# A routed vision-transformer layer: three dense blocks instead of two, tiles begun one pair earlier, clean-up per tile

## The diff under test

Blocks 4, 5 and 6 are dense, blocks 0 to 3 routed: 1792 tokens, 21 tiles in 11 pairs (before 25 in 13). Pairs of tiles begin at pair 7 of the last attention, so six begin in it. The table is made in block 5. The columns and choices of the first dense block are turned and copied inside the last attention, at pairs 4 to 6. The mask products use all 128 rows; for that POOL clears `hot_t` once, and `take_hot(0)` waits for it. `take_pair` makes the result of a tile pair finite with five more DVE operations, and the scatter waits for them. Four chunks of the first dense block come directly behind the last attention. The final part runs over the routed columns (0 to 15), blocks 4 and 5 together (16 to 23), and block 6, in this order; the routed ones have no clean-up, and the squares are DVE's.

```diff
-ROUND_BLOCKS = [range(0, 5)]
-DENSE = range(5, NB)
+ROUND_BLOCKS = [range(0, 4)]
+DENSE = range(4, NB)
-ENDS = [PARTS[0]] + [slice(j * GW, (j + 1) * GW) for j in DENSE]
-FINAL = [1, 0, 2]
+ENDS = [PARTS[0], slice(PARTS[0].stop, W - GW), slice(W - GW, W)]
-FIRST_TURN = 8
+FIRST_TURN = 7
...
-        sel = w1g[0:E].rearrange(...)
+        sel = w1g[:].rearrange(...)
-        hot_t = QL[0:E, 2 * BLK:4 * BLK].bitcast(BF16).rearrange("p (b t) -> p b t", t=BLK)
+        hot_t = QL[:, 2 * BLK:4 * BLK].bitcast(BF16).rearrange("p (b t) -> p b t", t=BLK)
...
             def scatter_results(t):
-                pool.wait_ge(s_yv, t + 1)
+                pool.wait_ge(s_ys, next(n for n, tiles in enumerate(TP) if t in tiles) + 1)
...
             for j in range(last):
-                if j == last - 1:
-                    scatter_rows(j - 1)
                 length_root(j)
                 norm_root(j)
                 if 0 < j < last - 1:
                     scatter_rows(j - 1)
                 dropped(j)
+            pool.wait_ge(s_exp, NPAIR * 4)
+            nc.gpsimd.memset(hot_t, 0.0).then_inc(s_clear, 1)
             for t in range(NTILE):
                 scatter_results(t)
...
                         if p == 9:
                             h2_rows(j - 1)
+                    if j == LAST_BLOCK and p == 5:
+                        take_x16(0)
+                    if j == LAST_BLOCK and p == 6:
+                        take_hot(0)
...
             def take_hot(b):
                 act.wait_ge(s_turn, b + 1)
-                nc.scalar.copy(hot_t[:, b], pHot[b]).then_inc(s_hott, 1)
-                nc.scalar.activation(hot_s[:, b], pHot[b], ACT.Copy, scale=wmax[0:E, 7:8]).then_inc(s_hott, 1)
+                if b == 0:
+                    act.wait_ge(s_clear, 1)
+                nc.scalar.copy(hot_t[0:E, b % 2], pHot).then_inc(s_hott, 1)
+                nc.scalar.activation(hot_s[:, b % 2], pHot, ACT.Copy, scale=wmax[0:E, 7:8]).then_inc(s_hott, 1)
...
             take_values(last)
             relus(TURNED - 2)
+            keep_expert(0)
+            take_columns(TURNED)
+            keep_expert(1)
+            relus(TURNED - 1)
+            take_columns(TURNED + 1)
             gate_exp(last - 1)
...
+                if n == TURNED + 2:
                     h2_rows(last)
+                    take_hot(1)
...
             def post_cols(j):
+                if j >= SHIFT:
+                    pe.wait_ge(s_hott, 2 * (j - SHIFT + 1))
...
-                if j == last and p == 0:
-                    positions(last - 2, False)
-                    round_counts(0)
+                if j == last and p == 4:
+                    turn_columns(0)
+                if j == last and p == 6:
+                    turn_choices(0)
...
                 if 1 < j < last and p == 3:
                     positions(j - 2, True)
+                    if j - 2 == ROUND_BLOCKS[0][-1]:
+                        round_counts(0)
...
-            pe.wait_ge(s_exp, PAIRS)
             turn_pair(TURNED)
             experts[TURNED] = pair_experts(TURNED)
-            for n in range(TURNED - 1, len(TP)):
+            dense_expert(0)
+            dense_expert(1)
+            hidden_pair(TURNED - 1, experts[TURNED - 1])
+            outputs_pair(TURNED - 2, experts.pop(TURNED - 2))
+            dense_outputs(0, 0)
+            turn_pair(TURNED + 1)
+            experts[TURNED + 1] = pair_experts(TURNED + 1)
+            post_sums(last)
+            for n in range(TURNED, len(TP)):
                 hidden_pair(n, experts[n])
...
+            for e in range(E):
+                dense_expert(2 * E + e)
+                if e == 0:
+                    dense_outputs(1, E // 2 - 1)
+                if e == 5:
+                    rows_back(1)
+                if e % 2 and e > 1:
+                    dense_outputs(2, (e - 3) // 2)
+            dense_outputs(2, E // 2 - 1)
+            rows_back(2)
...
                     if j == LAST_BLOCK and p == 1:
                         post_weight(j - 2)
-                        table_counts(0)
-                        post_slots(j - 2)
...
-                    if j == LAST_BLOCK and p == 4:
+                    if j == LAST_BLOCK - 1 and p == 9:
                         tile_table(0)
...
             def take_pair(n):
                 for q, t in enumerate(TP[n]):
-                    V_.tensor_scalar(xtile[:, t, 0:D], outputs_at(n)[:, q * D:(q + 1) * D], xtile[:, t, D + 1:D + 2], None,
+                    V_.tensor_scalar(raw[:, q], outputs_at(n)[:, q * D:(q + 1) * D], xtile[:, t, D + 1:D + 2], None,
                                     ALU.mult).then_inc(s_yv, 1)
+                step(V_.tensor_scalar(raw_ok[:, 0:k], raw[:, 0:k], 0.0, 0.0, ALU.mult, ALU.is_equal))
+                step(V_.tensor_scalar(raw_over[:, 0:k], raw[:, 0:k], BIG, None, ALU.is_gt))
+                step(V_.scalar_tensor_tensor(raw_over[:, 0:k], raw[:, 0:k], -BIG, raw_over[:, 0:k], ALU.is_lt, ALU.subtract))
+                step(V_.tensor_scalar(to, raw_over[:, 0:k], -INF_AS, None, ALU.mult))
+                V_.copy_predicated(to, raw_ok[:, 0:k].bitcast(U32), raw[:, 0:k]).then_inc(s_ys, 1)
...
+            dve.wait_ge(ld_y[0], 16)
+            step(V_.tensor_tensor(fin_t[:, q], y_all[:, q], h2_all[:, q], ALU.add))
+            final_center(0)
+            final_norm(0)
             take_rows(0)
             for c in range(COPIES):
                 choose(0, c)
+            take_rows(1)
+            for r in (1, 2):
+                if r == 2:
+                    take_rows(2)
+                final_finite(r)
+                final_bounds(r)
+                final_beyond(r)
+                final_add(r)
+                final_select(r)
+                final_center(r)
+                final_norm(r)
+                for c in range(COPIES):
+                    choose(r, c)
```

More of the change, by code:

```diff
@@ L479, in vit_layer @@
         s_cntc = sem("s_cntc")
+        s_ys, s_clear = sem("s_ys"), sem("s_clear")
         st_out = sem("st_out")
@@ L557, in _ @@
                              results[r].rearrange("(p w) d -> p (w d)", p=ROWS)).then_inc(ld_y[r], 16)
-            for i, n in enumerate(FINAL):
+            for n in range(len(ENDS)):
                 for c in range(COPIES):
-                    sp.wait_ge(s_out, i * COPIES + c + 1)
+                    sp.wait_ge(s_out, n * COPIES + c + 1)
                     for b in (0, 1):
@@ L884, in keep_chunk, with keep_expert @@
                 else:
-                    act.wait_ge(s_dense, (n - 2 * NE) // 4 + 1)
-                nc.scalar.activation(chunk_kept(n), chunk_at(b, c), ACT.Relu,
+                    act.wait_ge(s_dense, (n - 2 * NE) // (2 * FC) + 1)
+                c = n % CHUNKS
+                nc.scalar.activation(chunk_kept(n), chunk_at(n), ACT.Relu,
                                      bias=eb1s[:, c:c + 1]).then_inc(s_kept, 1)
+            def keep_expert(i):
+                for k in range(FC):
+                    keep_chunk(i * FC + k)
             def take_dense(b):
                 act.wait_ge(s_dense, CHUNKS // 4 * (b + 1))
-                nc.scalar.copy(yacc[:, b], dense_at(b)).then_inc(s_yacc, 1)
+                if b == 2:
+                    act.wait_ge(s_yb, 1)
+                nc.scalar.copy(yacc[:, b % 2], dense_at(b)).then_inc(s_yacc, 1)
             for j in range(NB):
@@ L898, in _ @@
             relus(TURNED - 2)
+            keep_expert(0)
[3 more added lines that the diff above has]
+            take_columns(TURNED + 1)
             gate_exp(last - 1)
[L900 to L901 removed]
+            for n in range(TURNED, len(TP)):
                 relus(n)
[L903 removed]
+                if n == TURNED + 3:
                     copy_columns(last)
[L905 to L907 removed]
+                keep_expert(n - TURNED + 2)
@@ L938, in _ @@
-            for r in FINAL:
-                square_final(r)
-            for i, n in enumerate(FINAL):
+            for i in range(len(TP) - TURNED + 2, E):
+                keep_expert(i)
+            gate_exp(last)
+            for e in range(E):
+                keep_expert(E + e)
+                if e == 0:
+                    take_dense(0)
+                if e == 1:
+                    dropped_rows(last)
+                if e == 2:
+                    take_x16(2)
+                if e == 3:
+                    take_hot(2)
+                if e in (4, 5, 6):
+                    keep_dropped(0, e - 4)
@@ L941, in _ @@
+            for e in range(E):
+                keep_expert(2 * E + e)
+                if e == 0:
+                    take_dense(1)
+                if e in (2, 3, 4):
+                    keep_dropped(1, e - 2)
+                if e == 5:
+                    for c in range(COPIES):
+                        keep_dropped(2, c)
+            take_dense(2)
+            for n in range(len(ENDS)):
                 for c in range(COPIES):
-                    act.wait_ge(s_out, i * COPIES + c + 1)
+                    act.wait_ge(s_out, n * COPIES + c + 1)
```

(7 more changed lines are left out.)

241 lines of the change are left out of this document (104 added, 137 removed).

## What the kernel has to compute

```python
f = _l2norm(feats); attn = softmax(f @ f.T)
h1 = layernorm(h + _l2norm(0.8 * f + 0.2 * attn @ f))
idx = argmax(softmax(x @ gate_w + gate_b)); prb = the probability of idx
kept = (position of the token in its expert's queue) < C
ybuf = relu(buf @ w1[e] + b1[e]) @ w2[e] + b2[e]
y = nan_to_num(ybuf[idx, pos] * (prb * kept), nan=0, posinf=1e4, neginf=-1e4)
out = layernorm(h1 + y)
```

## Baseline

| what | us |
|---|---|
| median of 3 runs | 392.38 |
| the three runs | 392.38, 395.88, 392.28 |
| the profiled execution, its whole time | 390.2 |
| the profiled execution, span of its instructions | 388.4 |
| busy in the span: PE, DVE, ACT, POOL | 305.2, 268.8, 181.0, 108.8 |

### Profiler output for the unedited kernel

The page is one execution under the profiler, slowest core; times in us unless marked ns, Lnnn a source line. Parts: engine busy times, 40 slices in busy tenths (PEclk is TensorE's granted clock), DMA queues, the critical chain, the costliest instruction groups (busy, mean ns, idle before and its releaser), DMA issues. The chain is left out here.

```text
span 388.4 us, 6404 instructions
## 1 busy us (share of the span) xinstructions
PE 305.2 (79%) x2135; PEld 179.6 (46%) x2135; DVE 268.8 (69%) x727; ACT 181.0 (47%) x343; POOL 108.8 (28%) x117
## 2 busy tenths in 40 slices
PE   3799546299998999999999989887899899990000
PEld 3569315285553554545555455355664554330000
DVE  2792486789899699998998989942145316409892
ACT  1461024246566556466564664554334655770100
POOL 2410000046246014436143365433112334000000
PEclk9997555689999899999999999898557999995555
DMA  7680000039200000000000000121000000200045
GB/s 192 156 156 2 0 1 2 1 135 408 81 2 2 0 2 6 9 3 12 2 6 8 1 14 14 32 51 26 6 5 7 8 15 10 59 2 19 0 95 137
DMA packets 12099, 16.34 MB, mean 42 GB/s; under 512 B 7727, under 2 KB 9860, under 8 KB 12066
## 3 DMA queue, kind: packets, MB, share of 16 engines
q1 hardware_dynamic: 9474, 11.81, 10.9%
q10 hardware_dynamic: 1152, 2.95, 3.0%
q0 software_dynamic: 1440, 1.17, 1.1%
HBM read 6.31 MB, written 9.73 MB: 41 GB/s over the span
## 5 line engine op out<-in xcount | busy, mean ns | idle before, releaser
L1755 DVE TENSOR_TENSOR esum<-esum,ex 128x896 f32<-128x896 f32 x77 | 85.8, 1114 | 5.3 <-ACT ex L788 1.0
L1101 PE MATMUL pR<-ex,V 128*64 128x448 f32 x336 | 83.5, 556 | 0.0
L788 ACT ACTIVATE ex<-pS 128x896 f32<-128x896 f32 (+1 forms) x63 | 55.5, 885 | 30.9 <-PE pS L1084 30.8
L1082 PE MATMUL pS<-QH,KHL 128*64 128x448 f16 x237 | 47.3, 359 | 0.3 <-issue 0.3
L1084 PE MATMUL pS<-QL,KHL 128*64 128x448 f16 x237 | 47.1, 357 | 0.0
L672 POOL DMA_INDIRECT results<-xtile x25 | 24.4, 975 | 51.3 <-DVE xtile L1800 47.4
L619 POOL TENSOR_TENSOR ps_small<-ps_small,half_neg 112x4 f32<-112x4 f32 x12 | 19.9, 1661 | 59.3 <-DVE ps_small L1626 34.7
L788 ACT ACTIVATE ex<-pR 128x896 f32<-128x896 f32 (+1 forms) x28 | 24.9, 889 | 17.5 <-PE pR L1084 17.5
L664 POOL DMA_INDIRECT records<-record,slot x20 | 25.8, 1290 | 18.8 <-DVE slot L1717 11.7
L1101 PEld LDWEIGHTS pR<-ex,V 128*64 128x64 f32 x336 | 25.2, 137 | 8.8 <-issue 1.7
L1082 PEld LDWEIGHTS pS<-QH,KHL 128*64 128x64 f16 x237 | 16.2, 110 | 18.1 <-issue 12.9
(11 more groups left out here) (317 smaller groups left out, 627.2 us busy)
## 6 DMA issues: line engine op xcount, KB each, us to landing
records<-xtile SPq DMA_DIRECT2D x7, 825.0 KB, 9.6
ew<-in_L_ffn_w SPq DMA_DIRECT2D x3, 512.0 KB, 9.1
img<-in_x SPq DMA_DIRECT2D x6, 196.0 KB
img<-in_x ACTq DMA_DIRECT2D x6, 196.0 KB
out_h<-big SPq DMA_DIRECT2D x6, 140.0 KB
out_h<-big ACTq DMA_DIRECT2D x6, 140.0 KB
xtile<-records SPq DMA_DIRECT2D x25, 33.0 KB, 1.8
img<-results SPq DMA_DIRECT2D x1, 560.0 KB, 4.3
```

Source lines behind the costliest of these rows:

```text
L788: nc.scalar.activation(o, i, ACT.Exp, scale=1.0 / (SPLIT * SPLIT)).then_inc(s_exp, 1)
L1082: MM(o[r], KHL[:, k0 + r.start:k0 + r.stop], QH[:, j * BLK:(j + 1) * BLK], start=True, stop=False)
L1101: i = MM(pR[t * D:(t + 1) * D, 0, 0:BLK], tile_values(2 * p + t), ex[:, g % NE, t], start=(p == 0), stop=(p == LAST - t))
L1755: i = V_.tensor_tensor(total, total, ex[:, g % NE], ALU.add)
```

## On the chip

The edit saved 4.4% of the run time.

The changed kernel takes 375.38 us (median of four runs, 374.66 to 380.02), where the kernel before takes 394.13 beside it: a ratio of 0.956, interval 0.945 to 0.968. The prediction was 381.5 us, range 372 to 393. Some executions here take longer, at a lower granted clock; ratios and their intervals leave these out, medians and ranges don't. The sign, the places and the order of the terms came out; two terms of PE were wrong in opposite directions and nearly cancelled.

The account below looks back on a forecast made before the run. PE paces 296.1 to 348.3, and at half clock 267.7 to 296.1; then a DVE tail. Span 278 + 84 + 15.6 = 377.6 us; with 1.8 outside the span and 2.2 to the median, 381.5, range 372 to 393.

Parts of the forecast that it names:

- 278 us, +10.3: Last attention: forecast to end at 278 instead of 267.7 us, after a late clear and a stretch at half clock.
- Values 7 were put at 253.2: Last attention: values 7 on PE start at 253.2 instead of 244.47 us, 8.7 us late, behind POOL's memset and `take_hot`.
- the variance: DVE's variance of block 5, which POOL's second root awaits: put 1.3 us earlier (bounds 0 and 3), root 246.8 to 248.5.
- I let the clock come back there: Last attention: half clock from values 7 through values 8, 5.9 us to 259.1, then pairs 9 to 12 at earlier pace.
- 84.2: PE after the attention: 67.9 us at full clock, +21.0 third dense block, -6.0 and -0.7, plus waits; bounds 81 and 88.
- I take 0.30, the row of the same statement: Dense chunks: the mask product over 128 rows takes 0.30 us, as over 8; the other end worth -2.4 us over 48 chunks.
- the clock stays full: PE behind the attention: full clock throughout, since four chunks follow the last values where ACT kept PE idle 2.0 us.
- The waits: PE behind the attention: 2.95 us as before, plus 1 us each at chunk 2 (`keep_chunk(0)`) and `post_cols(6)` (`take_hot(1)`).
- one of the signs: Sign against the forecast: a clock of 0.5 in the products behind the attention.
- the clock falls again after the attention: Rival, PE behind the attention: low clock as before costs 10 us, total 391.5, no change; chance 0.14.
- The tail: 15.6: From PE's end to span's end: 15.6 us instead of 40.1, as 4.3 past PE's end, 8.75 last block, 2.5 stores.
- The hidden costs: Attention: tile clean-up on DVE, 0.8 to 2.1 us a pair, hidden; nothing carried for the earlier table, bounds -1 and +2.

Follow-up runs that it names:

- the early clear: The changed kernel with POOL's clear of `hot_t` moved ahead of the root of block 5, nothing else: 368.22 us, ratio 0.941.

## Afterwards

### Why the prediction was right, and where it wasn't

**What each part is worth.** From the ratios, in a kernel of 392 us: the 128-row mask 2.9% (11.5 us), the squares on DVE from there 0.971 to 0.953 (7 us), third dense block, shorter tile list, order of the final part and the rest together 0.953 to 0.941 (5 us), and the late clear takes 0.941 back to 0.956 (6 us). The intervals reach some 2 us to either side of each ratio, and 4.5 us for the kernel after, so the last two are rough. The prediction saw the fourth, had the second inside its tail, and missed the first.

**Start to the end of the attention: right, by most of its steps.** It said 278 us, +10.3. The front part of the program, which the change doesn't touch, ran 3.4 us shorter in this execution (the DMA that shares out the values starts at 73.65 instead of 77.09 us), so 273.5 corresponds to 276.9: +9.2. Values 7 were put at 253.2 and came at 246.96 + 3.4 = 250.4. The step that was off is the variance: the root that waits for it came 3.9 us earlier than in the earlier trace rows (240.83 + 3.4 against 248.15), not 1.3, and so outside the bounds of 0 and 3. The memset (0.84 against 0.80), the dropped steps and `take_hot` were as priced. The clock did come back, as the step "I let the clock come back there" has it, but fell again inside the attention, to 0.73 from 264 us on; that gave back some of what the earlier variance had won.

**PE behind the attention: 84.2 against 81.4, by two errors.** The step "I take 0.30, the row of the same statement" is the one that failed: the 0.30 us of the mask and 0.28 in the last weight product of a chunk held a pause that comes from the change of row count, not from the mask's own columns. At 0.57 us a chunk the sum would have been 84.2 - 48 x 0.23 = 73.2. The step "the clock stays full" failed as well: 28.5 us at 0.91 and 12.0 at 0.57 cost 28.5 x 0.09 + 12.0 x 0.43 = 7.7 us, which makes 80.9 of the 73.2, beside 81.4 measured. The waits came out in sum (4.85 us without PE work, against 2.95 + 2) but not in place: chunk 2 did not wait, `post_cols(6)` waited 2.3 us and `turn_choices(1)` 1.8. That the total of this stretch came near is luck. The fall of the clock was one of the signs that the prediction had named against itself, and the rival "the clock falls again after the attention" happened in part; the chunks paid for it. With the early clear the later fall is shorter, not gone: from 288 to 326 us the granted clock is 0.87 in the kernel after and in the run without the clean-up, which both have the late wait, and 0.96 to 1.00 in the five runs with the early clear and a 128-row mask. So much of it goes with the late wait; by what path isn't shown.

The Trainium skill, "TensorEngine Tiling (Array Packing)", section "Key Properties", says that a change of the tiling mode drains TensorE. The runs agree, if a mask over 8, 32 or 64 rows beside products over 128 is such a change: some 0.1 us at each border, and none between products of 128 rows and 64 columns. The same skill, "TensorE: Matmul & The Clock Gate", section "Why this matters for your kernels", says that a single product over 32 rows takes as long as one over 128. Its duration does, 0.38 beside 0.36 us; the time is lost at its borders. The first rule gives no price, but read beside the 0.30 us of the mask in the chain it was a reason to look there.

**The tail: 15.6 against 17.75.** The place and the parts were right: the last block 8.86 us (8.75), block 4 and 5's norm 12.3 us (12.3). That norm ended 5.4 us past PE's end instead of 4.3, because the chunks behind the rows of block 5 became faster too (rows taken 6.9 us ahead of PE's end, not 8.1), and the stores took 3.5 instead of 2.5. The tail fell from 40.1 us partly because of the squares, 9.6 us of it by the run that moved them alone.

**The hidden costs were hidden.** The five steps per tile pair cost nothing that shows, as said. The earlier start of the tiles shows neither cost nor gain. The table made a block earlier was not varied by itself; no wait of PE in the profile after points to it.

What stays open: why the clock dips around the end of the attention in runs with and without the late clear (0.73 from 264.0 to 273.5 in the one, 0.75 from 266.75 to 273.5 in the other), why the late wait goes with a longer fall at 302, and whether the pauses between products keep the clock low in the kernel before or only go with it. The products that still change the row count (3 rows of bias, 8 rows of `b2e`, 64 rows of `post_gate`) weren't tried over 128 rows.

### What to carry to other kernels

Read the starts of neighbouring PE products, not their durations: a PE that counts as busy can lose over a quarter of a stretch in pauses between products of different row counts, and filling the rows of the small operand with zeros removes them. When a change gives an otherwise slack engine a duty that another engine's queue waits for, put it ahead of that engine's own waits; here 0.84 us of work behind a root cost 6 to 7. After a cut in the critical engine, walk the tail again: work that finished in time before is late by what was gained.

### What the runs showed of the hardware that was not expected

A product over fewer rows among products over 128 costs about 0.1 us at each border: chunks of six such products take 0.80 us with a mask of 8, 32 or 64 rows and 0.57 with 128 at the full clock, and 1.39 against 1.12 at the half level (279.67 to 281.06 in the kernel before, 281.24 to 282.36 with the mask alone changed). At the full clock each pause is as long as the weight load, 0.10 to 0.11 us, which between equal products runs beside the one ahead. The same pause stands where the rows are equal and the columns of the weights change, from the last product of a chunk (128 rows by 64 columns) to the hidden units of a tile pair (128 by 128), in the run with the early clear:

```profile
270.63 0.35 PE L1288 MATMUL pR<-QL,ew1l 128*64 128x448 f16 x2
...
270.91 0.10 PEld L1217 LDWEIGHTS pS<-xh,ew1h 128*128 x1 [0.36 <-issue]
```

The product behind starts at 270.91 too, 0.28 us after the one ahead instead of 0.19. No run took these pauses away.

And the low level of the clock ended sooner where the pauses of the mask were gone: behind like waits it lasted to 296.1 us in the kernel before, and to about 284.8 and 283 in the two runs of it with the 128-row mask, though from 279 us on PE counted as busy in all three.
